# Two attentions and two feed-forwards on one core: scan steps, weight work and the output projection moved to other slots

### What is the reference?

```python
def _bi_wkv(r, k, v, w, u, time_emb):       # r = x, k = v = side input
    tf = sigmoid(sum(time_emb))
    decay = exp(-exp(w)) * (0.5 + 0.5 * tf)
    ek = exp(min(k, 30)); ekv = ek * v
    # a_t = a_(t-1) * decay + ekv_t and b_t = b_(t-1) * decay + ek_t,
    # once forward (nf, df) and once backward (nb, db) over the 256 tokens
    euk = exp(min(u + k, 30))
    base = sigmoid(r) * (nf + nb - ekv + euk * v) / max(df + db - ek + euk, 1e-8)
    return base * (0.8 + 0.2 * tf)

def attn0(x, W, g1, g2, g3):                # 16 heads of 16
    w = heads(x @ W.T); q, k, v = rms_norm(w, g1), rms_norm(w, g2), rms_norm(w, g3)
    att = q @ k.T / 4
    return merge((softmax(att, -1) + softmax(att, -2)) @ v) @ W

def ffn0(x, weight, bias):                  # both rounded to fp8 e4m3, one scale each
    return (x_q @ w_q.T * (xs * ws)).astype(bfloat16) + bias

def attn1(x, w_q, w_k, w_v, w_o):           # rotary, causal at blocks of 64
    return softmax(mask(rope(q) @ rope(k).T / 4)) @ v @ w_o.T

def ffn1(x, w1, w2):                        # ternary weights, int8 activations
    return bitlinear(square(relu(bitlinear(x, w1))), w2)

# x: 4 batches x 256 tokens x 256 channels
x = x + attn0(_bi_wkv(x, side, ...), ...)
x = x + ffn0(_bi_wkv(x, side, ...), ...)
x = x + attn1(_bi_wkv(x, side, ...), ...)
x = x + ffn1(_bi_wkv(x, side, ...), ...)
```

### What does the change do?

In the first attention the output projection of a batch is split into two calls in slots 3 and 5 of the next batch, the values come ahead of the columns, and in `links` the product for y comes ahead of the columns' factors. `wkv(1)` goes from slot 0 to slot 1, the weight scale from slot 4 to slot 2, rounding of the weights from slots 20 and 29 to 3 and 5, and their ternary form from slots 33 and 35 to 28 and 29. The steps in the slots of the first attention are now 2 to 10. Step 11 has its inputs and forward scans in slots 30 and 31, one backward scan in slot 32 and the other between the attentions. Steps 12 to 15 all lie in slots 0 to 18 of the second attention. In the ramp batch 0 is transposed by `turn_both` into PS banks 0 and 1 (keys) and PM (queries), its values go to PS bank 3, VectorE copies the keys for the maxima, and `scores1(0)` waits for two slots of maxima, not four. All maxima but that of slot 1 use banks 2 and 3.

Hunks that only move a buffer or a count are left out.

```diff
@@ -197,4 +197,4 @@
         RAMP = 2
-        BEFORE = 3 * LAYERS
-        FILL = (2, 2, 2, 2, 1, 2, 1, 1)
+        BEFORE = 3 * B - 1
+        FILL = (2, 2, 1, 2, 1, 2, 2, 1)
 
...
@@ -208,4 +208,4 @@
 
-        LATE = {BEFORE + 1: (-8, -8, -7, 0, 3), BEFORE + 2: (1, 2, 4, 8, 10),
-                BEFORE + 3: (6, 7, 9, 12, 14)}
+        LATE = {BEFORE + 1: (0, 0, 2, 6, 8), BEFORE + 2: (3, 4, 6, 9, 11),
+                BEFORE + 3: (7, 8, 10, 13, 14), BEFORE + 4: (11, 12, 14, 17, 18)}
         PREP = {1: 1, 2: PAIRS, 3: 2 * PAIRS}
...
@@ -240,3 +240,3 @@
         def max_bank(n):
-            return 2 if n >= LEAD or n % 2 == 0 else 0
+            return 0 if n == 1 else 2
 
...
@@ -526,3 +526,6 @@
                     weight_abs(1)
+                if p == 1:
                     wkv(1)
+                if j == 2 and 1 <= b <= B:
+                    yT_copy(b - 1, "ytr0_done", "out0_done", "yT0_done", gv[:])
                 if p % 2 == 0 and 0 <= p // 2 - 1 < B * CH:
...
@@ -533,7 +536,5 @@
                     rms(bb)
-                if j == 3 and 1 <= b <= B:
-                    yT_copy(b - 1, "ytr0_done", "out0_done", "yT0_done", gv[:])
                 for bb in prep(p, 5):
                     kT_copy(bb, 0)
-                for bb in prep(p, 6):
+                for bb in prep(p, 7):
                     kT_copy(bb, 1)
...
@@ -545,8 +546,9 @@
                     prepare(n)
-                if p in (20, 29):
-                    weight_round((p - 20) // 9)
-                if p == 34:
+                if p in (3, 5):
+                    weight_round((p - 3) // 2)
+                if p == 28:
+                    prepare(BEFORE)
+                if p == 32:
                     for bb in range(B - 1):
                         tanh(1, bb)
-                    prepare(BEFORE)
 
...
@@ -604,3 +606,3 @@
                     act.wait_ge(S["pv1_done"], CH * (b - 2))
-                nc.scalar.activation(vt[:, b % 3, :, 0:D], PM[:, 0, :].rearrange("p (h d) -> p h d", d=D),
+                nc.scalar.activation(vt[:, b % 3, :, 0:D], (PS[:, 3, :], PM[:, 0, :])[b > 0].rearrange("p (h d) -> p h d", d=D),
                                      ACT.Copy).then_inc(S["v1_done"], 1)
...
@@ -620,5 +622,9 @@
                     act.wait_ge(S["mx_mm_done"], PAIRS * (b - 1))
-                nc.scalar.activation(kTb[b % 2], PM[:].rearrange("p k (c t) -> p (k c) t", t=T),
-                                     ACT.Copy).then_inc(S["kTb_done"], 1)
-                nc.scalar.activation(kT1[b % 3][:], PM[:].rearrange("p k (c t) -> p (k c) t", t=T),
+                rows = (PS[:, 0:2], PM[:])[b > 0]
+                if b >= 1:
+                    nc.scalar.activation(kTb[b % 2], rows.rearrange("p k (c t) -> p (k c) t", t=T),
+                                         ACT.Copy).then_inc(S["kTb_done"], 1)
+                else:
+                    act.wait_ge(S["kTb_done"], 1)
+                nc.scalar.activation(kT1[b % 3][:], rows.rearrange("p k (c t) -> p (k c) t", t=T),
                                      ACT.Copy).then_inc(S["kT1_done"], 1)
...
@@ -656,4 +662,2 @@
                     prepare(n)
-                if p == -PAIRS:
-                    prepare(BEFORE + 1)
                 for n in steps1(p, 3):
...
@@ -803,2 +807,7 @@
                 link(nc.vector.reciprocal(rec, rows[:, :, :, D]))
+                if b >= 1 and c == 0:
+                    dve.wait_ge(S["ytr0_done"], b)
+                nc.vector.tensor_tensor(ytok[:, :, c * 64:(c + 1) * 64].rearrange("p u (g d) -> p u g d", g=4),
+                                        rows[:, :, :, 0:D], rec[:, :, :, None].broadcast_to([P, TT, 4, D]),
+                                        ALU.mult).then_inc(S["y0_done"], 1)
                 if q == 0:
...
@@ -811,7 +820,2 @@
                                         ALU.mult).then_inc(S["vcols_done"], 1)
-                if b >= 1 and c == 0:
-                    dve.wait_ge(S["ytr0_done"], b)
-                nc.vector.tensor_tensor(ytok[:, :, c * 64:(c + 1) * 64].rearrange("p u (g d) -> p u g d", g=4),
-                                        rows[:, :, :, 0:D], rec[:, :, :, None].broadcast_to([P, TT, 4, D]),
-                                        ALU.mult).then_inc(S["y0_done"], 1)
 
...
@@ -852,5 +856,9 @@
                         links((p - 3) // 2)
-                    if i == 0 and j == 5 and 1 <= b <= B:
+                    if i == 0 and j == 6 and 1 <= b <= B:
                         residual("out0_done", b, 0, b - 1)
-                if not parts(p) and j == 5:
+                    if i == 0 and p == 2:
+                        gate(1)
+                        gated(0, 1)
+                        weight_scale()
+                if not parts(p) and j == 6:
                     residual("out0_done", b, 0, b - 1)
...
@@ -858,4 +866,2 @@
                     links((p - 3) // 2)
-                if p == 1:
-                    gate(1)
                 for n in steps0(p, 4, 4):
...
@@ -863,6 +869,7 @@
                 for bb in prep(p, 0):
-                    gated(0, bb)
+                    if bb > 1:
+                        gated(0, bb)
                 for bb in prep(p, 6):
                     low_parts(bb, 0)
-                for bb in prep(p, 7):
+                for bb in prep(p, 8):
                     low_parts(bb, 1)
...
@@ -877,7 +884,11 @@
                     nc.vector.tensor_copy(identb[:], ident[:])
-                if p == 4:
-                    weight_scale()
-                if p in (33, 35):
-                    weight_ternary((p - 33) // 2)
-                if p == 34:
+                if p in (28, 29):
+                    weight_ternary(p - 28)
+                if p == 30:
+                    inputs(BEFORE)
+                if p in (30, 31):
+                    ahead(BEFORE, p - 30)
+                if p == 32:
+                    behind(BEFORE, 0)
+                if p == 33:
                     dve.wait_ge(S["ktr0_done"], HALF * B)
...
@@ -885,3 +896,3 @@
                     nc.vector.memset(kp[:, :, :, D:SLOT], 0.0).then_inc(S["kp_clear"], 1)
-                    inputs(BEFORE)
+                if p == 34:
                     for bb in range(B - 1):
...
@@ -891,3 +902,2 @@
 
-            ahead(BEFORE, 0)
             gated(1, B - 1)
...
@@ -895,3 +905,2 @@
             nc.vector.tensor_reduce(sc8[:, 1:2], pm[:], AX, ALU.max).then_inc(S["xmax_done"], 1)
-            ahead(BEFORE, 1)
             dve.wait_ge(S["xbc_done"], 1)
...
@@ -904,3 +913,3 @@
                                         ALU.mult, saturate=False).then_inc(S["xq8_done"], 1)
-            behind(BEFORE, 0)
+            behind(BEFORE, 1)
             for b in range(B):
...
@@ -913,3 +922,2 @@
                     gated(2, 0)
-            behind(BEFORE, 1)
 
...
@@ -1048,2 +1056,6 @@
                     final(t)
+                if p == -PAIRS + 3:
+                    dve.wait_ge(S["ktr_done"], 1)
+                    nc.vector.tensor_copy(kTb[0], PS[:, 0:2].rearrange("p k (c t) -> p (k c) t",
+                                                                       t=T)).then_inc(S["kTb_done"], 1)
                 if p in (-2, 5, 13):
...
@@ -1177,15 +1189,17 @@
 
-            def project_both(b):
-                pe.wait_ge(S["yT0_done"], b + 1)
-                if b == 0:
-                    pe.wait_ge(S["ld_attn0p"], 16)
-                for n, (w, k, src) in enumerate(((w0[:, 1], 0, yT), (w0[:, 1], 1, yT), (w0p, 0, yB), (w0p, 1, yB))):
-                    if n == 2:
-                        pe.wait_ge(S["bc_done"], 2 * b + 1)
-                    if n == 3:
-                        pe.wait_ge(S["bc_done"], 2 * b + 2)
+            def project_both(b, part):
+                if part == 0:
+                    pe.wait_ge(S["yT0_done"], b + 1)
+                    if b == 0:
+                        pe.wait_ge(S["ld_attn0p"], 16)
+                else:
+                    pe.wait_ge(S["bc_done"], 2 * b + 2)
+                w, src = ((w0[:, 1], yT), (w0p, yB))[part]
+                for k in range(HALF):
                     for o in range(HALF):
                         ins = nc.tensor.matmul(PM[:, 1, o * T:(o + 1) * T], w[:, k, o * P:(o + 1) * P], src[:, k, :],
-                                               start=(n == 0 and o == 0), stop=(n == 3), skip_group_check=True)
-                ins.then_inc(S["out0_done"], 1)
+                                               start=(part == 0 and k == 0 and o == 0), stop=(part == 1 and k == 1),
+                                               skip_group_check=True)
+                if part == 1:
+                    ins.then_inc(S["out0_done"], 1)
 
...
@@ -1201,6 +1215,6 @@
                     turn_y(b - 1, "ytr0_done", [("y0_done", CH * b), ("qT0_done", 4 * min(b + 1, B))])
-                if p % 2 == 0 and 0 <= (p - 4) // 2 < B * CH:
-                    columns0((p - 4) // 2)
                 if p % 2 == 0 and 0 <= (p - 2) // 2 < B * CH:
```

(74 more changed lines are left out.)

### Where does the old version spend its time?

How to read it: one execution, slowest core, us unless ns; L and a number is a source line. 1 busy time by engine, 2 the same in 40 slices (tenths; PEclk the granted TensorE clock), 3 DMA queues, 4 the chain that set the end, 5 groups by cost and what they waited for, 6 DMA issues and landing times.

```text
span 382.1 us, 6022 instructions
## 1 busy us (share of the span) xinstructions
PE 267.1 (70%) x2294; PEld 166.1 (43%) x2294; DVE 256.4 (67%) x493; ACT 205.2 (54%) x348; POOL 42.0 (11%) x70
## 2 busy tenths in 40 slices
PE   0053557879788687554729989896978968987645
PEld 0042333546455344242314754663546633664413
DVE  2989757996996793499983895746535455435671
ACT  3845545976788776623436674593146423551422
POOL 2102101111011020021011110500200000000000
PEclk9996587989899589886966996997868975696876
DMA  4905533544476446002232041320000000000000
GB/s 148 404 11 111 108 57 57 111 90 93 102 158 133 91 84 123 17 0 55 55 57 55 2 90 22 63 50 0 3 0 2 14 15 0 3 27 2 15 14 27
DMA packets 8524, 23.58 MB, mean 62 GB/s; under 512 B 1584, under 2 KB 2992, under 8 KB 8112
## 3 DMA queue, kind: packets, MB, share of 16 engines
q0 software_dynamic: 4320, 15.73, 21.8%
q1 hardware_dynamic: 4176, 7.48, 5.7%
HBM read 6.43 MB, written 1.05 MB: 20 GB/s over the span
## 4 chain that ended last, share of the span: by engine, by line
PE 41%; DVE 29%; issue 13%; ACT 11%; DMA 4%; POOL 2%; DVEq 0%; ACTq 0%; POOLq 0%
PE PS L1305 6%; DVE bwd L716 4%; PE PM L1248 4%; DVE fwd L708 4%; PE PO L1133 4%; PE PO L1148 4%; DVE kp L944 3%; DMA fwd<-bwd 3%; PE PO L1320 3%; PE PO L1419 2%; ACT E L523 2%; PE PS L1396 2%; PE PM L1188 2%; DVE fwd L995 2%; PE PM L1078 2%
## 5 line engine op out<-in xcount | busy, mean ns | idle before, releaser
L944 DVE TENSOR_REDUCE kp<-PS 128x2 f32<-128x256 f32 x64 | 32.5, 551 | 34.2 <-PE PS L1284 34.1
L633 ACT ACTIVATE E<-PS 128x384 f32<-128x384 f32 x64 | 27.9, 491 | 35.4 <-PE PS L1305 35.4
L523 ACT ACTIVATE E<-PS,negc,escale 128x1024 f32<-128x1024 f32 x32 | 38.2, 1198 | 9.6 <-PE PS L1118 9.2
L1148 PE MATMUL PO<-E,vr 128*32 128x256 f32 x256 | 22.1, 472 | 19.1 <-ACT yB L507 10.5
L501 ACT ACTIVATE yc<-PO 128x256 f32<-128x256 f32 x32 | 12.6, 393 | 32.8 <-PE PO L1133 19.5
L1133 PE MATMUL PO<-E,kp 128*32 128x256 f32 x256 | 22.9, 484 | 9.3 <-ACT E L523 9.3
L1078 PE MATMUL PM<-w,sg 128*128 128x256 f32 x32 | 10.9, 500 | 19.6 <-DVE sg L731 19.6
L323 POOL DMA_DIRECT2D fwd<-mid x15 | 13.6, 909 | 87.9 <-DVE fwd L708 87.6
L1118 PE MATMUL PS<-TP 32*128 32x256 f16 x256 | 20.7, 288 | 3.6 <-DVE TP L758 2.4
L329 POOL DMA_DIRECT2D fwd<-bwd x15 | 13.3, 885 | 85.4 <-DMA fwd<-mid 43.2
L1248 PE MATMUL PM<-G,sg 128*128 128x512 f32 x32 | 19.7, 772 | 1.7 <-DVE sg L731 1.7
(11 more groups left out here) (179 smaller groups left out, 595.3 us busy)
## 6 DMA issues: line engine op xcount, KB each, us to landing
fwd<-mid POOLq DMA_DIRECT2D x15, 512.0 KB, 4.7
fwd<-bwd POOLq DMA_DIRECT2D x15, 512.0 KB, 4.6
kT<-in_kT SPq DMA_DIRECT2D x4, 256.0 KB, 6.5
xT<-in_xT SPq DMA_DIRECT2D x4, 256.0 KB, 5.8
G<-in_w SPq DMA_DIRECT2D x1, 1024.0 KB, 8.7
vt<-in_w SPq DMA_DIRECT2D x1, 1024.0 KB, 10.5
G<-in_attn SPq DMA_DIRECT2D x1, 1024.0 KB, 6.5
out<-ek SPq DMA_DIRECT2D x8, 128.0 KB, 1.7
```

What stands on the lines that cost most here:

```text
L523: nc.scalar.activation(E[:, p % 6], PS[:, 2 * (p % 2):2 * (p % 2) + 2, :], ACT.Exp, bias=negc[:], scale=escale[:]).then_inc(S["e0_done"], 1)
L633: nc.scalar.activation(E[:, p % 4, i, 0:384], PS[:, i, 0:384], ACT.Exp, scale=QSCALE).then_inc(S["e1_done"], 1)
L944: nc.vector.tensor_reduce(kp[:, b % 2, u * H + 2 * j:u * H + 2 * j + 2, D], PS[:, at0:at0 + 2, lo:hi], AX, ALU.max, negate=True).then_inc( ...
L1148: ins = nc.tensor.matmul(PO[SLOT * g:SLOT * (g + 1), 1, at:at + T], vr[:, q % 2, v * 4 + g, :], E[:, (2 * q + g // 2) % 6, g % 2, v * T:(v ...
```

### What were the times without the change?

| what | value |
|---|---|
| median of three runs | 379.29 us (378.58 to 379.66) |
| the profiled execution | 383.94 us, its span 382.1 us |
| mean granted TensorE clock | 0.826 of full speed |
| PE (TensorE matmul) busy | 267.1 us, 70% |
| DVE (VectorE) busy | 256.4 us, 67% |
| ACT (ScalarE) busy | 205.2 us, 54% |
| POOL (GpSimd) busy | 42.0 us, 11% |
| the chain that ended last | PE 41%, DVE 29%, issue 13%, ACT 11%, DMA 4% |

### What happened to the run time?

The kernel now needs 3.4% less time.

| | median | lowest to highest | ratio to before, 95% interval |
|---|---|---|---|
| before | 379.48 us, 4 runs | 378.58 to 384.23 | |
| the change | 368.62 us, 4 runs | 366.11 to 372.46 | 0.9663 (0.9607 to 0.9718) |

The change makes the kernel faster by 10.9 us by the medians. The profiled execution has a span of 367.1 us, against 382.1 us before, at nearly the same mean granted clock (0.823 against 0.826). The one before took 383.94 us, some 4.5 us more than its median, so about 4 of the 15.0 us between the two traces belong to that execution and not to the change; in which stage is not known.

What follows compares the result with a forecast made beforehand. VectorE was taken to bound the kernel from the first attention's end through the ramp to the first maximum. Gains of 8, 5.5 and 2 us less 3.5 us back made 12 us: 367.5 us, range 361 to 375.

Steps and rivals of the forecast that it cites:

- 8 us at the end of the first attention and behind it: First attention's end: earlier reciprocal and shorter VectorE list together bring the fp8 rounding forward by 7 to 8 us.
- 5.5 us in the ramp: Ramp to second attention: backward scan gone, about 1 us; shorter rotation-to-maxima step and earlier scores, 4.5 us more.
- 2 us at the start: First attention's start: slot 1's exponential avoids a 3.4 us transfer wait, TensorE's 4.2 us weight-scale wait goes: 1 to 3 us.
- 3.5 us in the second attention: Second attention: two more whole steps, 12 us of VectorE, fit in, but scans delay maxima: 2 to 5 us back.
- the values' order: End of the first attention: values before columns bring the last reciprocal forward by 1 to 2 us.
- the split projection: Last batch's projection, 3.2 us wait then 5.3 us in one piece: first half runs earlier, residual from 170.8 to near 165.
- VectorE's shorter list: Between attentions: two weight roundings (3.8 us), scan inputs (1.1), two forward scans (2.4) and the gate (0.7) leave VectorE.
- the backward scan taken from ahead of the rotation: Ramp: this scan goes, worth about 1 us, since the projection then binds.
- the forecast's 2.5: Ramp, rotation's end to first maximum: transposes and copies then bind, falling from 5.5 to about 2.5 us.
- The way to the slower side that the forecast feared: Second attention, slots 0 to 18: scans before maxima stop TensorE, 1.2 us each, 23 us not 3.5; 387 us; slower 0.07.

Runs made afterwards that it cites:

- the order alone: Kernel before with values ahead of columns, y ahead of columns' factors and split projection; wkv(1), gate(1), weight scale and roundings left where they were: 373.53 us, ratio 0.9811.

### Why the time came out as forecast, and two steps of the sum did not

The forecast was 367.5 us (361 to 375), the measured time 368.6 us. The sum behind it was 8 us at the end of the first attention and behind it, 5.5 us in the ramp, 2 us at the start, less 3.5 us in the second attention. The sums for the end of the first attention and for the ramp held. The gain in the first attention's slots and the price in the second attention were both taken far too small, and that the two errors cancelled was luck.

**The main cause.** The kernel is faster because the slots of the first attention run faster. With the changes to those slots alone, and the scan steps and ramp as before, the kernel took 367.3 us, against 379.3 us before and 368.6 us with the whole change. With everything but these, it took 388.3 us. In the trace the last exponential of the first attention came 15.3 us earlier, which is the whole difference of the two spans (382.1 and 367.1 us). It is waiting that went, and not work or clock: with these changes alone TensorE stood idle 18.5 us in that attention in place of 32.1, while it was busy 88.2 us in place of 87.2, at the same granted clock of 0.84.

**What in those slots.** Two things, of about the same size. The first is the order of two lists: the values stand ahead of the columns in TensorE's list, and y ahead of the columns' factors in VectorE's: these two swaps alone gave 374.8 us, 4.4 us less than before. The columns waited 10.5 us in all for ScalarE's copy of yB and 4.4 us for VectorE's factors, though nothing near needed them, and the values, which lead on to the next copy and reciprocal, stood behind them. ScalarE waited 19.5 us for values before and 2.7 us with the swaps. Part of this came back as other waits, and TensorE's idle time in the first attention fell by 4.2 us, from 32.1 to 27.9. By the Trainium skill, Perfetto Trace Analysis, section Sequencer Loop, an instruction is put into its engine's queue and waits there for its semaphores. The trace agrees: while the columns stood waiting, the values behind them did not run.

The second is the start. ScalarE had waited 3.4 us for a transfer ahead of slot 1's exponential, and TensorE 8.0 us for that exponential and 4.2 us for the weight scale. With slot 1's exponential ahead of the wait for the transfer, and gate 1 and the weight scale in slot 2, the kernel gained another 5.6 to 6.2 us (373.5 us without these moves, 367.9 and 367.3 us with them). The forecast had named ScalarE's 3.4 us and TensorE's 4.2 us, not TensorE's 8.0, and booked 1 to 3 us for the start. That step failed, and so did the one that gave the values' order 1 to 2 us. The last reciprocal did come forward as it said, from 6.1 to 4.9 us behind the last exponential with the swaps alone, but the swap acts in every pair of slots.

**Two parts of the change brought little or nothing.** The forecast said the split projection would bring the residual, which adds the last batch's projection to x, from 170.8 to near 165. It came at 147.6 us, but what counts is how far it stands behind the last exponential. Before the change that was 18.8 us. With all the first attention's changes, split projection included, and the rest as before, it was 18.7 us. With the projection whole and the moved steps it was 13.5 us, with both 10.9 us. So VectorE's shorter list is what brings it forward, and the split adds 2.6 us at most behind that. The roundings of the weights, moved from slots 20 and 29 to 3 and 5, brought nothing either: 367.3 us with them early, 367.9 us with them late.

**Between the attentions the sum was right.** From the last exponential to the fp8 rounding the stretch fell from 23.9 to 15.3 us, 8.6 us where 8 were booked for it and the earlier reciprocal. The moved steps bring most of it: with them and without the first attention's changes it was 17.8 us. From the fp8 rounding to the second attention's first exponential it fell from 26.6 to 21.2 us, 5.4 us where 5.5 were booked. Inside this sum one small step missed: the backward scan taken from ahead of the rotation was to bring 1 us, and from the fp8 rounding to the rotation's end it took 13.5 us before and after. From there to the first maximum it fell from 5.5 to 2.9 us, near the forecast's 2.5, and from the first maximum to the first exponential from 7.5 to 4.9 us. The ramp's own part, transposing into other banks and waiting for two slots of maxima, is worth 4.1 us: without it the change took 372.7 us.

**The price in the second attention was mis-sized, and its mechanism was another.** The forecast let two more steps in there cost 3.5 us, since VectorE had room for their 12 us and would only delay maxima. It cost 15.1 us (140.1 to 155.2): TensorE stood idle 29.0 us in place of 17.3 and was busy 126.2 us in place of 122.8. The moved steps were thus no gain at all: with them and without the ramp the kernel took 372.7 us, against 367.3 us with neither. The way to the slower side that the forecast feared, scans that stop TensorE ahead of each maximum, did not happen: TensorE waited 3.6 us in all for maxima (`DVE kp`), 2.2 before. TensorE's waits in the second attention before (total, times, longest):

```profile
PE PO L1381 <- DVE mid L978: 7.3, 2, 3.6
PE PO L1336 <- ACT yT L591: 3.3, 2, 2.3
...
PE PS L1305 <- ACT E L633: 0.4, 1, 0.4
```

and with the change:

```profile
PE PS L1347 <- ACT E L639: 7.5, 4, 4.2
PE PO L1423 <- DVE mid L986: 6.8, 2, 3.4
PE PO L1378 <- ACT yT L593: 5.4, 2, 4.7
PE PO L1461 <- ACT w L600: 2.2, 1, 2.2
PE PO L1386 <- DVE ytok L962: 2.2, 1, 2.2
PE PS L1326 <- DVE kp L952: 2.2, 2, 1.7
```

Waits for ScalarE (exponentials, yT and the turned queries) rise from 5.4 to 15.8 us over that stage, those for VectorE from 9.7 to 13.2 us. Each step takes a group of ScalarE work there, and it stands ahead of the exponential that TensorE waits for. ScalarE's timeline in slot 6, where the group is for two steps:

```profile
198.03 1.28 ACT L664 ACT_TABLE_LOAD   x1
199.33 0.72 ACT L430 ACTIVATE fwd<-fwd,lnmin 128x512 f32<-128x512 f32 x1
200.08 0.63 ACT L432 ACTIVATE fwd<-fwd 128x512 f32<-128x512 f32 x1
...
201.89 0.85 ACT L639 ACTIVATE E<-PS 128x384 f32<-128x384 f32 x2
```

and TensorE's across it:

```profile
196.19 0.92 PE L1347 MATMUL PS<-TP 32*128 32x256 f32 x8
...
202.51 1.72 PE L1347 MATMUL PS<-w,TP 32*128 32x256 f32 x7 [4.23 <-ACT E L639]
```

The table load takes 1.28 us and each step 1.3 us more, and TensorE stands still for 4.2 us. The Trainium skill, ScalarE: Activation LUTs, section What ACT_TABLE_LOAD costs, has about 1283 ns for the load itself, and the trace agrees with 1.28 us. The page adds a drain of about 1380 ns, and that does not show: the logarithm starts 0.02 us behind the load. Where such a group stands decides what it costs. Before, one of the same size, a load and two steps, stood in slot 0, while TensorE had a projection of 5.9 us to do, and TensorE waited only 0.4 us for an exponential in the whole stage. A like group in slot 17 makes TensorE wait 4.7 us for yT:

```profile
260.03 1.28 ACT L664 ACT_TABLE_LOAD   x1
...
263.36 0.60 ACT L593 ACTIVATE yT<-PO 128x512 f32<-128x512 f32 x1
```

The proof that it is ScalarE's list in slot 6: with the load and the two logarithms there left out, 2.7 us of work, the stage was 3.6 us shorter, 2.5 of them in slots 4 to 8; with VectorE's scans of two steps cut by 6 us in all, the stage stayed at 155.1 us. That accounts for one group; the others are argued from the waits.

**Another part of that price is one more table load, and TensorE's clock behind it.** Of the 15.1 us, slots 4 to 8 have 4.5 and slots 20 to 24 have 4.0. Slots 8 to 16, with two groups for a step before and after, have 5.0, which no run took apart. Slots 16 to 20, with the stop of 4.7 us in them, took 27.8 us in place of 27.7, at a clock of 0.80 in place of 0.75. The two stretches before, slots 4 to 8 and 20 to 24 (columns: window, its length, busy time and count of PE, PE's loads, VectorE, ScalarE, GpSimd, then the granted clock, the share of DMA and GB/s):

```profile
219.80:228.20 8.40, 7.32 (x78) 4.80 (x70) 8.33 (x16) 5.87 (x16) 1.78 (x2) 1.00 0.41 78
...
293.40:310.90 17.50, 12.18 (x115) 9.01 (x115) 9.86 (x26) 7.01 (x18) 0.00 (x0) 0.99 0.05 16
```

and after:

```profile
191.30:204.20 12.90, 8.20 (x85) 6.09 (x85) 10.76 (x19) 9.84 (x21) 2.75 (x4) 0.83 0.44 83
...
274.50:296.00 21.50, 15.08 (x122) 10.78 (x118) 9.81 (x26) 8.45 (x19) 0.00 (x0) 0.75 0.04 14
```

In slots 20 to 24 no step is left to compute, and still they take 21.5 us in place of 17.5 at a clock of 0.75 in place of 0.99, with TensorE busy 15.1 in place of 12.2 us. It was 0.74 or 0.75 there also without the ramp, with less ScalarE work, with short scans and without the first attention's changes, so none of these caused it. What they share is the place of the last logarithm. Before, it stood in slot 12, and the tanh of slot 13 behind it had the last table load of the stage ahead of it. Now it stands in slot 17, and the tanh of slot 21 has one more table load ahead of it. Before, that tanh and TensorE's matmuls that wait behind it on ScalarE's list:

```profile
301.14 0.59 ACT L579 ACTIVATE sg<-PM 128x512 f32<-128x512 f32 x1
...
303.37 1.03 PE L1419 MATMUL PO<-wq,kT 128*128 128x256 bf16 x8 [0.55 <-ACT w L598]
```

and with the change:

```profile
282.41 1.28 ACT L581 ACT_TABLE_LOAD   x1
283.70 0.60 ACT L581 ACTIVATE sg<-PM 128x512 f32<-128x512 f32 x1
...
285.93 1.87 PE L1461 MATMUL PO<-wq,kT 128*128 128x256 bf16 x8 [2.24 <-ACT w L600]
```

TensorE waits 2.2 us there in place of 0.6. The granted clock was 1.00 from 270 to 284 us and 0.50 from 286 to 296 us, where before it stayed at 1.00 from 290 to 310 us. In all five kernels with the moved steps this load is there, the wait is 2.0 or 2.2 us and the clock of these slots 0.74 or 0.75; in the five others there is no load, the wait is 0.6 us and the clock 0.88 to 0.99. No run left this load alone out, so that the clock fell because of it is argued and not shown.

### What carries over to other kernels?

In a list that is worked in order, put the work that leads on to the next step ahead of work that may wait, above all where the latter waits for another engine: two such swaps were worth 4.4 us here. When work is moved to where one engine has room, count its part on every engine, and what it makes other work there do; two scan steps fitted into VectorE's free time, while their logarithms stopped TensorE through ScalarE's list, and table loads in that stage rose from four to six. And when a sum comes out right, compare it stage by stage: here, by the traces, a gain taken 13 us too small at the front hid a cost taken 12 us too small at the back.

### What did the runs show that was not expected?

- Parts did not add up. The moved steps and the ramp cost 9.0 us on the kernel before (388.3 us) and 1.3 us on top of the first attention's changes (368.6 against 367.3 us); the 1.3 us lie within the spread.
- The clock of one stretch says little of the whole. In the last eleven slots of the first attention the granted clock rose from 0.87, a mix of its levels of 1.2 and 2.4 GHz, to 1.00, all of it at 2.4 GHz. But with the order alone it was 0.86 there, and over the whole first attention it went from 0.84 to 0.87, with 2.3 us less of busy time for TensorE and 12.2 us less of idle time.
- A stop of TensorE can cost more than its length. Behind the 4.2 us stop in slot 6 the granted clock was 0.50, its level of 1.2 GHz, from 202.5 to 208.0 us, where it had been 1.00 from 190.0 to 197.1 us, and the same scores took 1.72 us for seven matmuls where they had taken 0.92 us for eight. The Trainium skill, TensorE: Matmul & The Clock Gate, section What's actually happening, has the clock's rate follow how busy the engine has been of late, and these rows agree.
